# Pairs of query blocks two apart, and the output stored a quadrant at a time

## The diff under test

A pair p of query blocks was the blocks 2p and 2p+1; it is now a block and the next but one (0 and 2, 1 and 3, 4 and 6, ...). The two blocks' windows of keys then start 64 tokens apart and follow each other without overlap, and one 128x128 transpose puts V of both on 128 partitions, where four matmul records did it for each group of two KV heads before. The queries, the keys and the place of a pair's output in `qbuf` follow the new numbering. The output's quadrants are stored one by one: 8 stores of 256 KB (rows of 1 KB) for each tile in place of 4 of 512 KB (rows of 2 KB), each placed two segments after the one that finishes its quadrant.

```diff
--- before.py
+++ after.py
@@ -20,9 +20,11 @@
 VW = TILE + 32
 
 
+
 QB = 32
 KB = 48
 NPAIR = TILE // (2 * QB)
+PAIR0 = [QB * (4 * (p // 2) + p % 2) for p in range(NPAIR)]
 NEG = -1e30
 
 
@@ -256,12 +258,14 @@
                 SY.wait_ge(v_sum, 4 * j + i)
                 SY.dma_start(out=sum_dram(j, i), in_=opnd(o)).then_inc(d_st[o % NRING], 16)
 
-            def store_y(t, j):
-                c = 2 * (j - J_O)
-                SY.wait_ge(g_stage, 3 * (4 * t + j - J_V + 1))
-                for m in range(2):
-                    SY.dma_start(out=yout3[:, 4 * m + c:4 * m + c + 2, TILE * t:TILE * (t + 1)],
-                                 in_=R3[:, 4 * m + c:4 * m + c + 2, :]).then_inc(d_y, 16)
+            def store_y(t, j, m, n):
+                c = 4 * m + 2 * (j - J_O)
+                if (m, n) == (0, 0):
+                    SY.wait_ge(v_c11, 4 * t + j - J_V + 1)
+                else:
+                    SY.wait_ge(g_stage, 3 * (4 * t + j - J_V) + {(1, 1): 1, (1, 0): 2, (0, 1): 3}[m, n])
+                SY.dma_start(out=yout3[:, c:c + 2, TILE * t + 256 * n:TILE * t + 256 * n + 256],
+                             in_=R3[:, c:c + 2, 256 * n:256 * n + 256]).then_inc(d_y, 16)
 
             load_aux(0)
             for o in (0, 5, 2):
@@ -289,8 +293,10 @@
                             store_sum(b, 4)
                     if 9 + g < SLOTS * NT and 9 + g != 7:
                         load(9 + g)
+                    if k == 1 and t > 0:
+                        store_y(t - 1, J_O + 1, 1, 0)
                     if k == 2 and t > 0:
-                        store_y(t - 1, J_O + 1)
+                        store_y(t - 1, J_O + 1, 0, 1)
                     if k == 4 and t + 1 < NT:
                         SY.wait_ge(v_xn, 2 * (t + 1))
                         for half in range(2):
@@ -303,10 +309,14 @@
                             SY.dma_start(out=XR3[:, c:c + 2, :],
                                          in_=xin3[:, c:c + 2, HALO + TILE * t:HALO + TILE * (t + 1)]
                                          ).then_inc(d_xres[c % 4 // 2], 16)
-                    if k == 73:
-                        store_y(t, J_O)
-            store_y(NT - 1, J_O + 1)
-            SY.wait_ge(d_y, 16 * 4 * NT)
+
+                    for j in (J_O, J_O + 1):
+                        for s, m, n in ((2, 0, 0), (4, 1, 1), (5, 1, 0), (6, 0, 1)):
+                            if k == SEG * j + s + 2:
+                                store_y(t, j, m, n)
+            store_y(NT - 1, J_O + 1, 1, 0)
+            store_y(NT - 1, J_O + 1, 0, 1)
+            SY.wait_ge(d_y, 16 * 8 * NT)
 
         def tensor_program(T):
             def ln_stat(t):
@@ -378,7 +388,7 @@
                 else:
                     T.wait_ge(v_sub, NPAIR * t + p)
                 for sub in range(2):
-                    qo = 2 * QB * p + QB * sub
+                    qo = PAIR0[p] + 2 * QB * sub
                     for b in range(2):
                         for g in range(4):
                             for par in range(2):
@@ -458,11 +468,8 @@
                         for p in range(NPAIR):
                             for b in range(2):
                                 col = 256 * (p % 4) + 128 * b
-                                for sub in range(2):
-                                    ko = 2 * QB * p + QB * sub
-                                    tr = T.matmul((psX, psZ)[p // 4][64 * sub:64 * sub + 64, col:col + 128],
-                                                  VT3[:, b, ko:ko + 64], ident[:, :], start=True, stop=True,
-                                                  tile_position=(0, 64 * sub))
+                                tr = T.transpose((psX, psZ)[p // 4][:, col:col + 128],
+                                                 VT3[:, b, PAIR0[p]:PAIR0[p] + 128], ident[:, :])
                         tr.then_inc(t_vtr, 1)
                     if k == 11:
                         T.wait_ge(s_v, t + 1)
@@ -860,7 +867,7 @@
                         S.activation(khsq[:, :], psZ[:, 64:96], AF.Sqrt, bias=EPS_RM).then_inc(s_khstd, 1)
                     if k == 9:
                         S.wait_ge(v_c12, NB * t + 1)
-                        S.wait_ge(d_y, 16 * 4 * t)
+                        S.wait_ge(d_y, 16 * 8 * t)
                         S.drain()
                         S.activation(R3[:, 6:8, :], K3[:, :, HALO:KW], AF.Square).then_inc(s_ksq, 1)
                         S.wait_ge(t_vtr, t + 1)
@@ -894,7 +901,7 @@
                     if 33 <= k <= 54 and (k - 33) % 3 == 0:
                         p = (k - 33) // 3
                         S.wait_ge(t_pv, NPAIR * t + p + 1)
-                        S.copy(Q3[:, :, 2 * QB * p:2 * QB * p + 2 * QB].rearrange("p c (s q) -> p c s q", s=2),
+                        S.copy(Q3[:, :, PAIR0[p]:PAIR0[p] + 96].rearrange("p c (s q) -> p c s q", q=QB)[:, :, 0:3:2, :],
                                psZ.rearrange("p (s c q) -> p c s q", s=2, q=QB)[:, 0:8, :, :]).then_inc(s_o, 1)
                     if t + 1 < NT:
                         if k in (37, 38):
```

## The program it belongs to

```python
xn = layernorm(x)                                     # x: (4, 4096, 1024) float32
q, k, v = rms(xn @ wq.T), rms(xn @ wk.T), xn @ wv.T   # 16 query heads, 4 kv heads, 64 wide
rel = pos[None, :] - pos[:, None]                     # key minus query
masked = (rel > 0) | (rel < -16)                      # a window of 17 keys
attn = softmax(q k / 8 + slope[head] * rel, masked out)
x_prev = xn shifted by one token
r = sigmoid((mu_r * xn + (1 - mu_r) * x_prev) @ W_r)
kk = relu((mu_k * xn + (1 - mu_k) * x_prev) @ W_k) ** 2
y = x + (attn @ v) @ wo.T + r * (kk @ W_v)
```

## The kernel as it stood

| | |
|---|---|
| time, median of 3 runs | 1285.11 us (1258.59 to 1285.47) |
| the profiled execution's own time | 1259.38 us |
| its span, slowest core | 1256.6 us |
| spans of the 8 cores | 1252.3 to 1256.6 us |
| mean granted TensorE clock, by core | 0.991 to 0.999 |
| busy: TensorE / VectorE / ScalarE / GpSimd | 97% / 48% / 20% / 11% |
| chain that ended last | PE 94%, DVE 2%, the rest under 1% each or 1% |
| DMA engines, mean | 155 GB/s |

### Profiler output for the unedited kernel

One profiled execution on the slowest core, in us unless ns is written; L12 is line 12 of the kernel. 1 busy time (PEld: TensorE's weight loads), 2 busy tenths in 40 slices (PEclk: granted clock), 3 DMA queues, 4 the chain that ended last, 5 costly groups with the idle time before them and its releaser, 6 DMA issues.

```text
span 1256.6 us, 21032 instructions; the slowest of 8 cores (1252.3 to 1256.6 us)
## 1 busy us (share of the span) xinstructions
PE 1216.7 (97%) x8146; PEld 1022.7 (81%) x8146; DVE 608.4 (48%) x729; ACT 257.2 (20%) x351; POOL 135.5 (11%) x84
## 2 busy tenths in 40 slices
PE   2899999999999999999999999999999999999997
PEld 2787788888888878888888878888888887888886
DVE  2754656758851245464662144553665124434231
ACT  1011134420001123541001113442100112343000
POOL 0000000025220000003520000002422000000341
PEclk9999999999999999999999999999999999999999
DMA  6264344465696443464578444346459443446532
GB/s 177 82 221 151 135 142 161 136 219 177 197 224 205 137 129 123 136 176 150 155 188 237 134 134 131 125 133 185 151 165 206 132 144 125 128 125 186 152 116 67
DMA packets 61584, 194.62 MB, mean 155 GB/s; under 512 B 7728, under 2 KB 8368, under 8 KB 61488
## 3 DMA queue, kind: packets, MB, share of 16 engines
q1 hardware_dynamic: 61488, 193.28, 51.3%
HBM read 161.80 MB, written 31.46 MB: 154 GB/s over the span
## 4 chain that ended last, share of the span: by engine, by line
PE 94%; DVE 2%; DVEq 1%; SPq 1%; issue 1%; ACT 0%; DMA 0%; POOLq 0%; ACTq 0%
PE psC L370 36%; PE psB L370 24%; PE psA L370 24%; PE psX L386 2%; PE psZ L409 2%; PE psZ L415 1%; PE psY L396 1%; DVEq L690 1%; PE psX L419 1%; SPq L223 1%; PE psX L463 1%; PE psZ L463 1%; PE psX L314 0%; DVE xbuf L560 0%; DVEq L683 0%
## 5 line engine op out<-in xcount | busy, mean ns | idle before, releaser
L370 PE MATMUL psC<-t,ring 128*128 128x256 f32 x2112 | 480.5, 380 | 0.8 <-DVE u2buf L609 0.5
L370 PEld LDWEIGHTS psC<-t,ring 128*128 128x128 f32 x2112 | 397.7, 190 | 63.6 <-issue 11.0
L370 PE MATMUL psB<-t,ring 128*128 128x256 f32 x704 | 160.4, 381 | 0.0
L370 PEld LDWEIGHTS psB<-t,ring 128*128 128x128 f32 x704 | 132.1, 190 | 24.2 <-issue 7.1
L370 PE MATMUL psA<-xnbuf,ring 128*128 128x256 f32 x640 | 148.3, 385 | 2.5 <-DVE xnbuf L564 2.5
L370 PEld LDWEIGHTS psA<-xnbuf,ring 128*128 128x128 f32 x640 | 122.2, 192 | 21.4 <-issue 4.0
L801 ACT COPY s1buf<-psA 128x512 f32<-128x512 f32 x44 | 25.8, 586 | 442.9 <-PE psA L370 372.0
L621 DVE TENSOR_TENSOR c22buf<-s1buf,psC 128x512 f32<-128x512 f32 x44 | 30.3, 688 | 168.3 <-PE psC L370 168.1
L920 POOL TENSOR_TENSOR rbuf<-rbuf,xrbuf 128x512 f32<-128x512 f32 x8 | 10.1, 1265 | 916.8 <-DVE rbuf L614 916.8
L609 DVE TENSOR_TENSOR u2buf<-s1buf,psC 128x512 f32<-128x512 f32 x44 | 30.3, 688 | 124.9 <-PE psC L370 122.9
L370 PE MATMUL psB<-xnbuf,ring 128*128 128x256 f32 x320 | 72.4, 378 | 0.0
(11 more groups left out here) (155 smaller groups left out, 1242.0 us busy)
## 6 DMA issues: line engine op xcount, KB each, us to landing
ring<-w_raw SPq DMA_DIRECT2D x132, 512.0 KB, 3.7
ring<-w_sum SPq DMA_DIRECT2D x132, 512.0 KB, 3.4
w_sum<-ring SPq DMA_DIRECT2D x44, 512.0 KB, 3.9
xbuf<-xin SPq DMA_DIRECT2D x8, 1024.0 KB, 11.4
xrbuf<-xin SPq DMA_DIRECT2D x16, 512.0 KB, 9.9
yout<-rbuf SPq DMA_DIRECT2D x16, 512.0 KB, 9.5
aux<-w_raw SPq DMA_DIRECT2D x11, 512.0 KB, 5.5
mask<-c_mask SPq DMA_DIRECT2D x2, 192.0 KB, 8.8
```

The lines of the kernel that those rows point to most:

```text
L370: mm = T.matmul(bank[:, co, :], w[:, 256 * ch + 128 * co: 256 * ch + 128 * co + 128], mov[:, ch, :], start=(s in (0, 1, 4) and ch == 0 and ...
```

## Expected

The prediction took TensorE to bound the kernel nearly everywhere. From 1259.4 us it subtracted 6.8 us for V's transposes and 1.4 us at the end, giving 1251.2 us; it stated 1251.5 us, range 1245 to 1279 us.

## Timing with the edit

The edit saved 0.81% of the run time.

| | before | after |
|---|---|---|
| time, median of 10 runs | 1284.91 us (1258.11 to 1471.9) | 1273.46 us (1247.5 to 1461.14) |
| the profiled execution's own time | 1259.38 us | 1247.5 us |
| its span, slowest core | 1256.6 us | 1245.9 us |
| mean of the 8 cores' spans | 1254.95 us | 1244.15 us |
| TensorE busy, records | 1216.7 us, 8146 | 1208.5 us, 7954 |

The ratio of comparable runs is 0.9919, 95% interval [0.9899, 0.9938]: of 1258.4 us that is 10.2 us less, with 7.8 to 12.7 as the interval.

The account below looks back on a forecast made before the run.

Parts of the forecast that it names:

- What bounds the kernel: TensorE, busy 97% of the span and 94% of the last-ending chain; what leaves its queue comes off the time one for one.
- The transpose's price: V to token order: sixteen 128x128 transposes at 0.12 us each, about 2.0 us for 3.65, saving 1.7 us a tile, 6.8 us.
- The end: After GpSimd's last addition: one 256 KB store left, half the issue, a quarter of the data; 3.1 us for 4.5, 1.4 saved.
- The stores in the middle: Extra output stores mid-kernel come when their quadrants are in, so hold up no weight load; nothing else waits there.
- The rival: V's transposes don't overlap, 0.27 us each, adding 3.0 us; small-row stores eat the end's gain: about 1262 us; no separate chance.
- The other half of the rival: At the kernel's end, the small rows of the stores eat the 1.4 us gain; no separate chance given.
- The sum and the number: Whole kernel: 1259.4 - 6.8 - 1.4 = 1251.2 us, stated as 1251.5 us; within 2% at chance 0.92.

## Review

### Why the prediction was partly right, and where it missed

**The main cause.** Putting V into token order (V's block) took TensorE 3.65 us a tile and now takes 1.75, because each fp32 transpose is one record of about 0.109 us where an ordinary fp32 matmul of the same 128x128 is two of 0.112. With the transposes written as ordinary matmuls of the same size the block was 3.57 us. So of the gain in the block and the segment of work behind it the transpose form is 7.3 us over four tiles, and the full width by itself 1.1. From the first tile's block to GpSimd's last addition the work became 8.0 to 8.3 us shorter on each of the eight cores, and those rows account for 8.4. The other 2.0 us come from the end: 256 KB are left to store after the last addition in place of 1 MB.

**What bounds the kernel: right.** The forecast was that whatever leaves TensorE's queue comes off the time one for one. The rows of V's block and the segment behind it lost 8.4 us and the stretch from the first block to the last addition, which holds them, 8.2. With V's block made 3.1 us a tile longer, by running the matmuls of its two halves one after the other, 12.4 us were added and the same stretch grew by 12.5.

**The transpose's price: right in kind, a tenth too high.** The forecast took 0.12 us for each of sixteen, 2.0 us, from four transposes of the probabilities that held the engine 0.49 us between their neighbours. In a row of sixteen a transpose took 0.109 us, 1.75 us in all: 1.9 us saved a tile in place of 1.7, 0.8 us over four tiles. That so short a group carries the step to the next kind of work with it is the likely reason; no run was made for it.

**A term was missing: the segment behind.** The forecast priced the block alone. In the kernel before the segment of 16 records after it took 3.65 us where others took 3.45; after the change, and with ordinary matmuls of full width, it took 3.46. It stayed 3.65 when V was turned 64 tokens at a time in the new pairs. So 0.19 us a tile, 0.8 us in all, were a cost of the half-width matmuls that fell on the work behind them; the step into them cost another 0.15 us, which was part of the 3.65 us of the block. The Trainium skill, TensorEngine Tiling (Array Packing), Key Properties, says that a change of tiling mode drains TensorE; the trace agrees in that both changes cost time, 0.15 us into half width and 0.19 back, and does not show the drain itself.

**The end: right in direction, too small.** The forecast guessed 3.1 us from the last addition to the end, halving the issues and quartering the data, and so 1.4 us saved. Measured on the slowest core: 2.5 us in place of 4.55, so 2.0 saved. The term that was too small is the data's: about 1.8 us stay as they were, and 1.05 MB before against 0.26 MB now at some 375 GB/s make 2.8 and 0.7 us; the second store's issue ran beside the first one's data and cost nothing of its own. With one store of 512 KB left for the end in place of one of 256 KB, the two slowest cores took 3.1 and 3.2 us, by this account 3.2, but the other six 3.4 to 4.1 us. So the account holds where the rate stays near 375 GB/s; on three cores it fell, on the other three it hardly did and the end took longer all the same, and why is open.

**The stores in the middle: right.** The forecast was that they hold up no load; with the new stores alone TensorE had no new wait, and V's block and the segment behind it took what they took before.

**The rival: wrong.** The way to a slower kernel that the forecast named had the transposes run at their full 0.27 us each. The records do last 0.272 us, yet start every 0.109 us. The Trainium skill, TensorE: Matmul & The Clock Gate, Part 4: PE-mode transpose, gives about 275 ns for a transpose of 128x128 in a kernel, measured in bf16; the trace agrees for a single fp32 record (272 to 273 ns), which is how long it takes and not how often one can start. The other half of the rival, that the smaller stores eat the gain at the end, did not come either: 2.0 us were saved there.

**The sum and the number.** The forecast subtracted 6.8 + 1.4 = 8.2 us from the profiled execution's 1259.4 us. What is measured is 8.4 + 2.0 = 10.4 us by the rows and 10.2 us by the ratio (7.8 to 12.7), a quarter more: 0.8 us from the transposes, 0.8 from the segment behind and 0.6 from the end. The step that failed for the stated time was its base. It took the one profiled execution, 25.7 us under the median of 1285.11 us, and so stated a fall of 33.6 us, 2.6%, from that median, beside a chance of 0.92 for a change within 2%. The median afterwards was 1273.46, 11.45 us under the 1284.91 of the kernel before, and it lies in the range of 1245 to 1279 us only because the upper part was left for the spread. The comparable single times, 1247.5 to 1249.64 us, lie 2 to 4 us under the forecast. A gain of 8 us should have been given as a ratio, or from the median.

### What to carry to other kernels

Before two small matmuls are merged to save time, look whether they already run beside each other: records of half width that start every 0.055 us in alternating halves cost as much per pair as one of full width at 0.112. What merging may open is another form: an fp32 transpose of 128x128 is one record where the matmul against the identity is two, and laying data out so that 128 wanted columns lie next to each other was worth 1.8 us a tile here for that. No run here tried the transpose form at half width. At the end of a kernel count the bytes that can leave only after the last operation: 1.05, 0.52 and 0.26 MB ended it 4.55, 3.1 and 2.5 us after the last addition on the slowest core.

### What the runs showed of the hardware

- Half-width fp32 matmuls in alternating halves of the array overlap fully: 32 records in 1.75 us, against 16 in 1.75 us when they are sorted by half. For the whole block of 64 it is 3.65 against 6.75 us.
- Going over to half-width fp32 matmuls cost 0.15 us, and going back to full width cost the following segment 0.19 us.
- In the kernel before, cores 4 and 5 ended their last additions at 1249.51 and 1249.49 us, and their spans ended 7.0 and 7.1 us later, not 4.5 as on the other six cores. The stretches of core 5 there (GB/s last):

```profile
1251.00:1252.00 1.00, 0.00 (x0) 0.00 (x0) 0.00 (x0) 0.00 (x0) 0.00 (x0) 0.50 1.06 356
1252.00:1253.00 1.00, 0.00 (x0) 0.00 (x0) 0.00 (x0) 0.00 (x0) 0.00 (x0) 0.50 1.16 238
1253.00:1254.00 1.00, 0.00 (x0) 0.00 (x0) 0.00 (x0) 0.00 (x0) 0.00 (x0) 0.50 1.12 172
```

The engines stayed busy while the rate fell from 356 to 172 GB/s. That the two cores' stores met somewhere is a possible reading, and no run here was made for it. Ending together is not enough by itself: cores 3 and 7 ended their last additions at 1251.65 and 1251.54 us, 0.1 us apart, and needed 4.55 us like the rest.
